# The exchanged halves of a rotation from two 64-row matmuls, in a transformer block on eight cores

## The chip, the cores and the metric

The kernel runs on the 8 NeuronCores of one Trainium2 chip, two dies of four cores. Each core has TensorE (PE, matrix products into PSUM), VectorE (DVE), ScalarE (ACT), GpSimd (POOL) and SyncE (SP, which issues the DMAs). The metric is the device time in microseconds of the slowest of the eight cores.

## What is computed

The reference takes x of 4 batches x 512 tokens x 128 and three steps: a half-weighted feed-forward step, a plain similarity attention, and the feed-forward step again with the same weights.

```
def reference(x, ...):
    x = x + 0.5 * _L0_ffn_ref(_layernorm(x, axis=-1), ...)
    x = x + _L0_attn_ref(_layernorm(x, axis=-1))
    x = x + 0.5 * _L0_ffn_ref(_layernorm(x, axis=-1), ...)
    return x
```

`_L0_ffn_ref` is a latent attention with 16 heads of 8 and causal mask, followed by a mixture of four experts of which the best is taken. In its attention, queries and keys are rotated:

```
        def apply_rope(x):
            ...
            x1, x2 = (x[..., :half], x[..., half:])
            return jnp.concatenate([x1 * cos - x2 * sin, x1 * sin + x2 * cos], axis=-1)
```

A rotation is thus one product with cos and one product of the exchanged halves with sin (its sign in the table), and their sum. Only this step is touched by the change.

## The kernel before

Two cores share a batch. A core computes the first feed-forward step and the similarity attention for all 512 tokens (item 0) and the last feed-forward step for its own 256 tokens (item 1, keys for all 512). Activations stand transposed, features on the 128 partitions and tokens in columns. The columns of the weights for queries and keys are ordered so that all first halves of the heads lie on partitions 0 to 63 and all second halves on 64 to 127. An exchange of halves is an exchange of these two blocks of partitions.

The order of all work is one hand-written string, MERGE, in which each letter takes the next step of a stream: "f" is FRONT (T_X, moments, LATENT, zn, T_Z, K, split_k), "q" is QUERY (norm, T_N or T_OWN, Q, split_q), "g" the gathers PUT_Q and PUT_K, "m" the row maxima, "s" scores, and so on. Every engine runs through the same list and does its part of each step, so each engine's queue is in this order. A step named in capitals is a product on TensorE into one of three PSUM banks, W[0], W[1] and W[2]. The third is one half of the score bank score2 and joins only between ("own", 0, 0) and ("max", 0, LAST). `work_banks` deals out the banks in turn: a step takes the bank that has been idle longest, and TensorE waits until the earlier user has been read (`w_free`). WARM lists, for some steps, how many dummy bf16 matmuls of 512 columns TensorE runs ahead of them (`keep_warm`, L1119), after the wait for the bank and before the wait for the operands; they stand in TensorE's queue like any other work.

The rotation (`rope`, L1346 to L1363) runs on VectorE for K and for Q of each item. It reads the product from its bank: rope_a is the product with cos (128 partitions, L1357). rope_b is two products of 64 partitions with sin, each written to the other half of the partitions (L1360), and then the bank is free. L1363 adds the two. Then `split` takes the leading bits (L1368), ScalarE rounds them (L734), VectorE forms the rest (L1371), and the gathers PUT_Q0 to PUT_K3 (L923) bring the parts to the rows in which the score matmuls read them. ScalarE copies each gather out of its bank (qs, ks), and the row maxima and scores follow (L1142, L1159, L1384).

In item 0 stand around the rotation on TensorE: K and Q (L886, f32, 512 columns each), four dummies, V (L904), nine dummies, PUT_Q0, PUT_K0. In item 1: T_OWN, five dummies, Q (256 columns), T_Z (L881), four dummies, K, PUT_Q0, V, nine dummies, PUT_K0. An f32 matmul is two instructions on TensorE in the trace.

Of the kernel before, what the change touches and what calls it, by code (L numbers as in the profile page):

```python
# [20 lines left out]
ALU = mybir.AluOpType  # L21
# [3 lines left out]
P = 128  # L25
# [105 lines left out]
FRONT = ("T_X", "moments", "LATENT", "zn", "T_Z", "K", ("split_k", 0))  # L131
QUERY = (("norm", "T_N", "Q", ("split_q", 0)), ("norm", "T_OWN", "Q", ("split_q", 0)))
# [90 lines left out]
def work_banks():  # L223
# [25 lines left out]
    ('work', 'CENTER', 0): 2, ('work', 'LATENT', 0): 2, ('work', 'T_Z', 0): 8, ('work', 'LATENT_W', 0): 4,  # L249
    ('work', 'V', 0): 4, ('work', 'PUT_Q0', 0): 9, ('max', 3, 1): 3, ('max', 6, 1): 5,  # L250
    ('work', 'T_MAX2', 0): 21, ('work', 'HIDDEN0', 1): 4, ('work', 'RROW', 1): 15, ('work', 'DOTS0', 1): 4,
    ('work', 'LATENT', 1): 3, ('work', 'T_OWN', 1): 9, ('work', 'Q', 1): 5, ('work', 'K', 1): 4,
    ('work', 'PUT_K0', 1): 9, ('max', 0, 2): 1, ('work', 'T_OUT1', 2): 3, ('work', 'T_O', 2): 3,
    ('work', 'WO', 2): 1, ('work', 'T_X2', 2): 2, ('work', 'LOGIT', 2): 2, ('work', 'T_OH', 2): 4,
    ('work', 'HIDDEN0', 2): 1, ('max', 8, 1): 5, ('max', 10, 1): 4, ('work', 'SUM21', 2): 3,
    ('max', 14, 2): 1, ('score', 3, 1): 1}
# [9 lines left out]
def program(nc, x_in, out, w):  # L266
    ctx = ExitStack()
    with ctx:
# [38 lines left out]
        sin = sb("sin", [P, T])  # L307
# [14 lines left out]
        own_sin = sb("own_sin", [P, OWN])  # L322
# [197 lines left out]
        def _(sp):  # L520
# [7 lines left out]
            for dst, src in ((cos, w["cos"]), (sin, w["sin"]), (minus_at, w["minus_at"])):  # L528
                sp.dma_start(dst[:, :], src).then_inc(tables, 16)
# [1150 lines left out]
```

## Time and profile before

| | us |
|---|---|
| median of 3 runs | 225.76 (225.69 to 225.84) |
| profiled execution, its own time | 227.11 |
| its span on core 0, the slowest | 225.3 |
| spans of the eight cores | 222.3 to 225.3 |
| TensorE matmuls busy (core 0) | 194.9 (87%) |
| VectorE busy | 119.1 (53%) |
| ScalarE busy | 92.4 (41%) |
| GpSimd busy | 48.9 (22%) |

The times of single instructions below are from the profiled execution, on core 0 if no other is named, counted from the start of its span. A row of a timeline gives the start, the duration until the last end of its group, engine, line and operation, and the idle time before it with what ended it. The end of a matmul is modelled and holds a tail that overlaps the next one; where matmuls follow one another, the distance between two starts tells what one costs. PEclk is the granted clock of TensorE as a share of 2.4 GHz.

### The profile page before, as it was taken

To read this page: it belongs to the slowest core of one execution; us is meant where nothing else is said; L and a number is where in the kernel's file an instruction comes from. 1 tells how busy PE (TensorE), PEld (TensorE's weight loads), DVE (VectorE), ACT (ScalarE), POOL (GpSimd) and SP (SyncE) were. 2 spreads that over 40 slices of the span, in tenths; PEclk is the share of its full clock that TensorE was granted. 3 is DMA by queue.
4 is the path that set the end of the run, shared out by engine and by line. 5 is a ranking of instruction groups with operands and counts; after the bars stand their busy time and mean duration, and the time that the engine had idled before them with its cause. 6 is when DMAs were issued, how large, how long until landed. Compare 5 with 4: busy or idle time off the path is not lost.

```text
span 225.3 us, 3755 instructions; the slowest of 8 cores (222.3 to 225.3 us)
## 1 busy us (share of the span) xinstructions
PE 194.9 (87%) x1343; PEld 129.4 (57%) x1353; DVE 119.1 (53%) x455; ACT 92.4 (41%) x166; POOL 48.9 (22%) x123
## 2 busy tenths in 40 slices
PE   3995789959598899999999979798896789998995
PEld 1643346623245556599899636564473456545994
DVE  5259489397996433413531315669598831126100
ACT  3040876000014899555455264123711435422451
POOL 6760004040013255200200110140000437510000
PEclk9999985785769999699999999888866555588888
DMA  2696000000000000000000000000000000000000
GB/s 60 123 251 209 0 3 0 0 0 4 0 0 0 3 0 1 3 3 0 0 3 1 3 0 0 0 0 0 3 0 1 0 3 0 4 0 0 0 3 23
DMA packets 3738, 3.97 MB, mean 18 GB/s; under 512 B 1540, under 2 KB 3208, under 8 KB 3464
## 3 DMA queue, kind: packets, MB, share of 16 engines
q1 hardware_dynamic: 3720, 3.74, 6.4%
q8 instruction: 11, 0.18, 0.3%
q14 instruction: 7, 0.06, 0.1%
HBM read 3.60 MB, written 0.13 MB: 17 GB/s over the span
## 4 chain that ended last, share of the span: by engine, by line
PE 66%; DVE 20%; ACT 6%; issue 4%; POOL 2%; DMA 1%; DVEq 0%; ACTq 0%
PE score L1176 11%; PE work L989 8%; PE work L1119 8%; DVE score L1384 7%; PE score L1159 5%; PE score L1142 3%; PE work L865 3%; PE work L895 3%; PE score L1119 2%; PE work L904 2%; PE work L886 2%; PE work L923 2%; PE work L872 2%; PE work L897 2%; PE work L896 2%
## 5 line engine op out<-in xcount | busy, mean ns | idle before, releaser
L762 ACT ACTIVATE pT<-score 128x768 f32<-128x768 f32 (+2 forms) x40 | 30.7, 849 | 46.0 <-PE score L1159 46.0
L1119 PE MATMUL work<-mask_q,ident_b 128*128 128x512 bf16 x96 | 30.3, 452 | 3.9 <-DVE rope_b_k L1360 2.1
L1176 PE MATMUL score<-w,hid 128*128 128x128 f32 x192 | 31.6, 290 | 0.1
L1384 DVE CUSTOM_DVE_ANT_0 score<-score,mask_q 128x128 f32<-128x128 f32 (+3 forms) x64 | 29.2, 522 | 4.6 <-PE score L1142 4.5
L1176 PEld LDWEIGHTS score<-w,hid 128*128 128x128 f32 x192 | 26.7, 201 | 0.8 <-ACT hid L853 0.5
L853 ACT ACTIVATE hid<-work,b 128x256 f32<-128x256 f32 x38 | 18.0, 475 | 17.3 <-PE work L897 17.3
L632 POOL TENSOR_SCALAR_AFFINE_SELECT pT<-pT 128x256 f32<-128x256 f32 x32 | 12.1, 407 | 53.4 <-ACT pT L762 53.4
L1142 PE MATMUL score<-ks,qs 32*128 32x256 f32 (+3 forms) x96 | 17.8, 507 | 5.6 <-DVE row_max L1384 4.9
L989 PE MATMUL work<-pT,v 128*32 128x256 f32 (+3 forms) x320 | 21.2, 410 | 0.6 <-DVE qs L1406 0.3
L1159 PE MATMUL score<-qs,ks 32*128 32x256 f32 (+3 forms) x160 | 18.7, 375 | 3.4 <-DVE row_max L1384 1.8
L1119 PEld LDWEIGHTS work<-mask_q,ident_b 128*128 128x128 bf16 x101 | 11.1, 117 | 15.5 <-issue 7.9
L1384 DVE CUSTOM_DVE_ANT_0 score<-score,own_mask 128x512 f32<-128x512 f32 (+1 forms) x32 | 16.8, 589 | 5.8 <-PE score L1142 5.7
L652 POOL TENSOR_TENSOR pT<-pT,own_keep 128x128 int32<-128x128 int32 (+1 forms) x24 | 12.4, 549 | 33.2 <-ACT pT L762 33.2
L1159 PEld LDWEIGHTS score<-qs,ks 32*128 32x128 f32 x160 | 13.1, 242 | 10.0 <-issue 4.8
L1142 PEld LDWEIGHTS score<-ks,qs 32*128 32x128 f32 x96 | 8.5, 229 | 14.5 <-DVE row_max L1384 8.6
L989 PEld LDWEIGHTS work<-pT,v 128*32 128x32 f32 x320 | 10.4, 134 | 8.5 <-issue 3.9
L895 PE MATMUL work<-xe,w 128*128 128x256 f32 x38 | 14.4, 379 | 1.0 <-DVE xe_low L1486 0.9
L1384 DVE DVE_READ_ACCUMULATOR2_ANT row_max<- 128x1 f32 x96 | 13.3, 138 | 0.0
L1119 PE MATMUL score<-mask_q,ident_b 128*128 128x512 bf16 x33 | 10.8, 466 | 1.9 <-DVE row_max L1384 1.8
L1486 DVE SCALAR_TENSOR_TENSOR xe<-chosen,n2T_high 128x256 fp32r<-128x256 bf16 x12 | 5.1, 423 | 11.9 <-PE work L897 7.6
L897 PE MATMUL work<-xe,w 128*128 128x256 f32 x38 | 11.0, 291 | 0.0
L896 PE MATMUL work<-xe_low,w 128*128 128x256 f32 x38 | 11.0, 290 | 0.0
(244 smaller groups left out, 301.4 us busy)
## 6 DMA issues: line engine op xcount, KB each, us to landing
hid<-in_W1T SPq DMA_DIRECT2D x1, 1024.0 KB
w<-in_W2T SPq DMA_DIRECT2D x1, 1024.0 KB, 10.6
x_rows<-in_x SPq DMA_DIRECT2D x1, 256.0 KB, 3.0
cos<-in_cos SPq DMA_DIRECT2D x1, 256.0 KB, 4.3
sin<-in_sin SPq DMA_DIRECT2D x1, 256.0 KB, 4.4
own_cos<-in_own_cos SPq DMA_DIRECT2D x1, 128.0 KB, 9.9
own_sin<-in_own_sin SPq DMA_DIRECT2D x1, 128.0 KB, 9.8
pick_own<-in_pick_own SPq DMA_DIRECT2D x1, 128.0 KB, 8.9
```

Source lines behind the costliest of these rows:

```text
L652: ins = pool.tensor_tensor(bits, bits, own_keep[:, 0:n, :].rearrange("p n q -> p (n q)").unsqueeze(1).to_broadcast([P, 2, n * STEP]), ALU. ...
L762: nc.scalar.activation(dst, src, ACT.Exp, scale=SCALE).then_inc(sc_free[i].sem, 1)
L853: nc.scalar.activation(hid[:, c % 4, 0:OWN], W[i][:, 0:OWN], ACT.Relu, bias=b1[:, c:c + 1])\
L895: pe.matmul(bank[:, 0:cols], high, x_high, start=True, stop=False)
L896: pe.matmul(bank[:, 0:cols], high, x_low, start=False, stop=False)
L897: return pe.matmul(bank[:, 0:cols], low, x_high, start=False, stop=True)
L989: last = pe.matmul(bank[32 * j:32 * j + 32, q0:q0 + seen], v[:, col:col + 32], pT[:, g % 2, j, at:at + seen], start=(kt == 0 and g % 2 == ...
L1119: pe.matmul(bank[:, :], ident_b[:, :], mask_q[:, :], start=True, stop=True)
L1142: last = pe.matmul(SC[i][:, j, to:to + cols], q_rows[:, (first + qt) * P:(first + qt + 1) * P], k_rows[:, 0:cols], start=True, stop=True)
L1159: last = pe.matmul(SC[i][:, j, at:at + seen], k_rows[:, k0:k0 + P], q_rows[:, base + q0:base + OWN], start=True, stop=True)
L1176: last = pe.matmul(accum_y[:, t * P:(t + 1) * P], hid[:, c % 4, t * P:(t + 1) * P], w2[:, c, :], start=False, stop=(c == NCH - 1 and t == ...
L1384: ins = V_.tensor_tensor_reduce(SC[i][:, j, to:to + cols], SC[i][:, j, to:to + cols], masks[:, T - cols:T], 1.0, LOWEST, ALU.add, ALU.max, ...
```

## The change

The product of the exchanged halves reads its operand from a bank of its own. Two new steps, KTURN behind each K and QTURN behind each Q, compute it: two matmuls with the same moving operand and one half of the weight's columns each, written to the other half of the partitions. rope_b then is one VectorE product on 128 partitions. The tables of sine are loaded with their halves exchanged, each in two DMAs of 64 rows. The string MERGE gets the four new steps (its rows tell a reader nothing and stand here as one line), WARM keeps the same entries in another order, and the counts on which three waits stand are raised to match the DMAs.

```
-FRONT = ("T_X", "moments", "LATENT", "zn", "T_Z", "K", ("split_k", 0))
-QUERY = (("norm", "T_N", "Q", ("split_q", 0)), ("norm", "T_OWN", "Q", ("split_q", 0)))
+FRONT = ("T_X", "moments", "LATENT", "zn", "T_Z", "K", "KTURN", ("split_k", 0))
+QUERY = (("norm", "T_N", "Q", "QTURN", ("split_q", 0)), ("norm", "T_OWN", "Q", "QTURN", ("split_q", 0)))
...
-ff1fffq650qfq8f7qsgggumggmtgg3tmmsgmsmtmm2mpmmmmmmmmmmmtmmm4tstssttstmttpssttppsstspssttpsscpspcsscp
+ff1fffq650qffqq8f7qsgggumggmtgg3tmmsgmsmtmm2mpmmmmmmmmmmmtmmm4tstssttstmttpssttppsstspssttpsscpspcss
...
-            for dst, src in ((cos, w["cos"]), (sin, w["sin"]), (minus_at, w["minus_at"])):
-                sp.dma_start(dst[:, :], src).then_inc(tables, 16)
+            for dst, src in ((cos[:, :], w["cos"]), (turned_sin[0:P // 2, :], w["sin"][P // 2:P, :]), (turned_sin[P // 2:P, :], w["sin"][0:P // 2, :]),
+                             (minus_at[:, :], w["minus_at"])):
+                sp.dma_start(dst, src).then_inc(tables, 16)
...
+            def turned_product(weight, rhs):
+
+                def emit(bank):
+                    for half in range(2):
+                        h0, h1 = P // 2 * half, P // 2 * (1 - half)
+                        last = pe.matmul(bank[h1:h1 + P // 2, 0:rhs.shape[1]], weight[:, h0:h0 + P // 2], rhs, start=True, stop=True)
+                    return last
+                return emit
...
+                if name == "QTURN":
+                    return turned_product(wq[:, :], own_nT[:, :] if item else nT[:, :])
+                if name == "KTURN":
+                    return turned_product(wk[:, :], znT[:, :])
...
-                V_.tensor_tensor(rope_a[s][:, 0:cols], W[i][:, 0:cols], of_cos[:, :], ALU.mult)
-                for half in range(2):
-                    h0, h1 = 64 * half, 64 - 64 * half
-                    ins = V_.tensor_tensor(rope_b[s][h1:h1 + 64, 0:cols], W[i][h0:h0 + 64, 0:cols], of_sin[h0:h0 + 64, :], ALU.mult)
-                ins.then_inc(w_free[i].sem, 1)
+                V_.tensor_tensor(rope_a[s][:, 0:cols], W[i][:, 0:cols], of_cos[:, :], ALU.mult).then_inc(w_free[i].sem, 1)
+                dve.wait_ge(*filled(item, name + "TURN"))
+                V_.tensor_tensor(rope_b[s][:, 0:cols], W[turn][:, 0:cols], of_sin[:, :], ALU.mult).then_inc(w_free[turn].sem, 1)
                 dve.wait_ge(*read_out(item, name))
+                dve.wait_ge(*read_out(item, name + "TURN"))
```

own_sin becomes own_turned_sin in the same way, with 256 columns.

On TensorE in item 0, from K to PUT_Q0 (work0 and work1 are the banks W[0] and W[1]; mask_q,ident_b are the dummies), before:

```order
L886 MATMUL work0<-znT,wk 128x512
L886 MATMUL work1<-nT,wq 128x512
L1119 MATMUL work0<-mask_q,ident_b 128x512 x4
L904 MATMUL work0<-wv,znT 128x128 x4
L1119 MATMUL work1<-mask_q,ident_b 128x512 x9
L923 MATMUL work1<-parts,put_at_q 128x512 x2
```

and now:

```order
L888 MATMUL work0<-znT,wk 128x512
L907 MATMUL work1<-znT,wk 64x512 x2
L888 MATMUL work0<-nT,wq 128x512
L907 MATMUL work1<-nT,wq 64x512 x2
L1134 MATMUL work0<-mask_q,ident_b 128x512 x4
L915 MATMUL work0<-wv,znT 128x128 x4
L1134 MATMUL work1<-mask_q,ident_b 128x512 x9
L934 MATMUL work1<-parts,put_at_q 128x512 x2
```

Q moves from the second bank to the first, which rope_a of K has to free before, and each turned pair takes the second bank. V and the dummies stand behind QTURN now; the first four wait for rope_a of Q instead of rope_b of K, the nine for rope_b of Q as they did.

On TensorE in item 1, from Q to PUT_K0 (score2 is the bank W[2]), before:

```order
L886 MATMUL work0<-own_nT,wq 128x256
L881 MATMUL score2<-ident,zn 128x128 x4
L1119 MATMUL work1<-mask_q,ident_b 128x512 x4
L886 MATMUL work1<-znT,wk 128x512
L923 MATMUL work0<-parts,put_at_q 128x256 x2
L904 MATMUL score2<-wv,znT 128x128 x4
L1119 MATMUL work1<-mask_q,ident_b 128x512 x9
L923 MATMUL work1<-parts,put_at_k 128x512 x2
```

and now:

```order
L888 MATMUL work0<-own_nT,wq 128x256
L907 MATMUL score2<-own_nT,wq 64x256 x2
L883 MATMUL work1<-ident,zn 128x128 x4
L1134 MATMUL work0<-mask_q,ident_b 128x512 x4
L888 MATMUL work0<-znT,wk 128x512
L907 MATMUL score2<-znT,wk 64x512 x2
L934 MATMUL work1<-parts,put_at_q 128x256 x2
L915 MATMUL work0<-wv,znT 128x128 x4
L1134 MATMUL score2<-mask_q,ident_b 128x512 x9
L934 MATMUL score2<-parts,put_at_k 128x512 x2
```

The two pairs stand ahead of T_Z and ahead of PUT_Q0, and the banks of T_Z, K, PUT_Q0, V and PUT_K0 are dealt anew: V now waits for the bank that rope_a of K frees, the nine dummies for the one that rope_b of K frees (KTURN's; before, K's own).

On VectorE, the rotations of item 0, before:

```order
L1357 TENSOR_TENSOR rope_a_k<-work0,cos 128x512 [waits w_full0,parts_readyk,tables]
L1360 TENSOR_TENSOR rope_b_k<-work0,sin 64x512 x2
L1363 TENSOR_TENSOR rope_a_k<-rope_a_k,rope_b_k 128x512 [waits w_free0]
L1357 TENSOR_TENSOR rope_a_q<-work1,cos 128x512 [waits w_full1,parts_readyq,tables]
L1360 TENSOR_TENSOR rope_b_q<-work1,sin 64x512 x2
L1363 TENSOR_TENSOR rope_a_q<-rope_a_q,rope_b_q 128x512 [waits w_free1]
```

and now:

```order
L1373 TENSOR_TENSOR rope_a_k<-work0,cos 128x512 [waits w_full0,parts_readyk,tables]
L1375 TENSOR_TENSOR rope_b_k<-work1,turned_sin 128x512 [waits w_full1]
L1378 TENSOR_TENSOR rope_a_k<-rope_a_k,rope_b_k 128x512 [waits w_free1,w_free0]
L1373 TENSOR_TENSOR rope_a_q<-work0,cos 128x512 [waits w_full0,parts_readyq,tables]
L1375 TENSOR_TENSOR rope_b_q<-work1,turned_sin 128x512 [waits w_full1]
L1378 TENSOR_TENSOR rope_a_q<-rope_a_q,rope_b_q 128x512 [waits w_free1,w_free0]
```

One instruction of 128 partitions stands for two of 64, with a wait for the pair's bank (w_full1) ahead of it.

## Rows read from the trace of the kernel before

**Rows 1.** Spans of the cores, with mean granted clock of TensorE.

```profile
core 0: 225.3 us, clock 0.830
...
core 5: 222.3 us, clock 0.859
```

**Rows 2.** Chain of waits: start, length in us, what stood on it.

```profile
24.33 0.62 ACT parts L734
...
155.45 0.70 DVE rope_b_k L1360
...
156.46 2.27 PE work L1119 x8
```

**Rows 3.** Timeline of VectorE, item 0: start, duration, instruction.

```profile
16.74 0.69 DVE L1357 TENSOR_TENSOR rope_a_k<-work,cos 128x512 f32<-128x512 f32 x1 [1.33 <-PE work L886]
17.45 1.39 DVE L1360 TENSOR_TENSOR rope_b_k<-work,sin 64x512 f32<-64x512 f32 x2
...
21.72 0.69 DVE L1363 TENSOR_TENSOR rope_a_q<-rope_a_q,rope_b_q 128x512 f32<-128x512 f32 x1
```

**Rows 4.** Timeline of TensorE, item 0.

```profile
15.51 1.10 PE L886 MATMUL work<-znT,wk 128*128 128x512 f32 x2
16.44 1.02 PE L886 MATMUL work<-nT,wq 128*128 128x512 f32 x2
...
21.97 1.89 PE L1119 MATMUL work<-mask_q,ident_b 128*128 128x512 bf16 x8 [1.15 <-DVE rope_b_q L1360]
25.09 0.71 PE L923 MATMUL work<-parts,put_at_q 128*128 128x512 f32 x2 [1.23 <-ACT parts L734]
```

**Rows 5.** Timeline of TensorE, a weighted sum of four 32-wide tiles.

```profile
179.94 1.93 PE L989 MATMUL work<-pT,v 128*32 128x256 f32 x24 [0.28 <-POOL pT L652]
```

**Rows 6.** Stretches: length, busy of PE, PEld, DVE, ACT, POOL; granted clock, DMA share.

```profile
150.50:158.30 7.80, 6.84 (x31) 3.95 (x32) 6.51 (x14) 2.72 (x6) 0.13 (x1) 0.81 0.00 0
180.00:181.90 1.90, 1.90 (x28) 1.13 (x28) 0.62 (x3) 0.00 (x0) 0.62 (x2) 0.50 0.00 0
```

**Rows 7.** Timeline of TensorE, item 1.

```profile
150.58 0.70 PE L886 MATMUL work<-own_nT,wq 128*128 128x256 f32 x2
151.10 0.70 PE L881 MATMUL score<-ident,zn 128*128 128x128 f32 x4
151.63 1.22 PE L1119 MATMUL work<-mask_q,ident_b 128*128 128x512 bf16 x4
152.68 1.23 PE L886 MATMUL work<-znT,wk 128*128 128x512 f32 x2
154.15 0.53 PE L923 MATMUL work<-parts,put_at_q 128*128 128x256 f32 x2 [0.25 <-DVE parts L1371]
154.50 1.24 PE L904 MATMUL score<-wv,znT 128*128 128x128 f32 x8
...
158.34 0.92 PE L923 MATMUL work<-parts,put_at_k 128*128 128x512 f32 x2
159.09 0.44 PE L923 MATMUL work<-parts,put_at_q 128*128 128x256 f32 x2
159.35 0.70 PE L923 MATMUL score<-parts,put_at_k 128*128 128x512 f32 x2
159.88 0.45 PE L1119 MATMUL score<-mask_q,ident_b 128*128 128x512 bf16 x1
...
160.75 0.56 PE L923 MATMUL work<-parts,put_at_q 128*128 128x256 f32 x2
161.13 0.70 PE L923 MATMUL work<-parts,put_at_k 128*128 128x512 f32 x2
161.76 0.97 PE L1142 MATMUL score<-ks,qs 32*128 32x256 f32 x4
```

**Rows 8.** Timeline of SyncE's queue: start and duration of an issue.

```profile
5.88 0.43 SPq L529 DMA_DIRECT2D sin<-in_sin  x1
```

**Rows 9.** DMA issues: KB each, median us from issue to landing.

```profile
minus_at<-in_minus_at SPq DMA_DIRECT2D x1, 0.5 KB, 4.3
```

More of the change, by code:

```diff
@@ L248 @@
 WARM = {
[L249 to L256, printed above, removed]
+    ('work', 'CENTER', 0): 2, ('work', 'LATENT', 0): 2, ('work', 'LATENT_W', 0): 4, ('work', 'PUT_Q0', 0): 9,
+    ('work', 'T_MAX2', 0): 21, ('work', 'T_Z', 0): 8, ('work', 'V', 0): 4, ('max', 10, 1): 4,
+    ('max', 3, 1): 3, ('max', 6, 1): 5, ('max', 8, 1): 5, ('score', 3, 1): 1, ('work', 'DOTS0', 1): 4,
+    ('work', 'HIDDEN0', 1): 4, ('work', 'K', 1): 4, ('work', 'LATENT', 1): 3, ('work', 'PUT_K0', 1): 9,
+    ('work', 'Q', 1): 5, ('work', 'RROW', 1): 15, ('work', 'T_OWN', 1): 9, ('max', 0, 2): 1,
+    ('max', 14, 2): 1, ('work', 'HIDDEN0', 2): 1, ('work', 'LOGIT', 2): 2, ('work', 'SUM21', 2): 3,
+    ('work', 'T_O', 2): 3, ('work', 'T_OH', 2): 4, ('work', 'T_OUT1', 2): 3, ('work', 'T_X2', 2): 2,
+    ('work', 'WO', 2): 1}
 WORK_AT = work_banks()
@@ L306, in program @@
         cos = sb("cos", [P, T])
-        sin = sb("sin", [P, T])
+        turned_sin = sb("turned_sin", [P, T])
         ident = sb("ident", [P, P])
@@ L535, in _ @@
             sp.dma_start(w2[:, :, :], w["W2T"]).then_inc(w2_loaded, 16)
-            for dst, name in ((own_cos[:, :], "own_cos"), (own_sin[:, :], "own_sin"), (pick_own[:, :, :], "pick_own"),
-                              (own_mask[:, T - PER_BATCH * P:T], "own_mask"), (own_seen[:, :], "own_seen")):
-                sp.dma_start(dst, w[name]).then_inc(own_tables, 16)
+            for dst, src in ((own_cos[:, :], w["own_cos"]), (own_turned_sin[0:P // 2, :], w["own_sin"][P // 2:P, :]),
+                             (own_turned_sin[P // 2:P, :], w["own_sin"][0:P // 2, :]), (pick_own[:, :, :], w["pick_own"]),
+                             (own_mask[:, T - PER_BATCH * P:T], w["own_mask"]), (own_seen[:, :], w["own_seen"])):
+                sp.dma_start(dst, src).then_inc(own_tables, 16)
             sp.wait_ge(*y_free.at(N_PASS, 0))
@@ L802, in _ @@
                         if item == g == 0:
-                            act.wait_ge(tables, 48)
+                            act.wait_ge(tables, 16 * 4)
                         act.wait_ge(*filled(item, k))
@@ L1349, in rope @@
                 i, cols = bank_of(item, name), (QUERIES[item], T)[s]
-                of_cos, of_sin = (own_cos, own_sin) if item and s == 0 else (cos, sin)
+                turn = bank_of(item, name + "TURN")
+                of_cos, of_sin = (own_cos, own_turned_sin) if item and s == 0 else (cos, turned_sin)
                 if item == 0:
-                    dve.wait_ge(tables, 48)
+                    dve.wait_ge(tables, 16 * 4)
                 elif s == 0:
-                    dve.wait_ge(own_tables, 16 * 5)
+                    dve.wait_ge(own_tables, 16 * 6)
                 dve.wait_ge(*parts_ready[s].at(item, 0))
                 dve.wait_ge(*filled(item, name))
-                V_.tensor_tensor(rope_a[s][:, 0:cols], W[i][:, 0:cols], of_cos[:, :], ALU.mult)
-                for half in range(2):
-                    h0, h1 = 64 * half, 64 - 64 * half
-                    ins = V_.tensor_tensor(rope_b[s][h1:h1 + 64, 0:cols], W[i][h0:h0 + 64, 0:cols], of_sin[h0:h0 + 64, :], ALU.mult)
-                ins.then_inc(w_free[i].sem, 1)
+                V_.tensor_tensor(rope_a[s][:, 0:cols], W[i][:, 0:cols], of_cos[:, :], ALU.mult).then_inc(w_free[i].sem, 1)
+                dve.wait_ge(*filled(item, name + "TURN"))
+                V_.tensor_tensor(rope_b[s][:, 0:cols], W[turn][:, 0:cols], of_sin[:, :], ALU.mult).then_inc(w_free[turn].sem, 1)
                 dve.wait_ge(*read_out(item, name))
+                dve.wait_ge(*read_out(item, name + "TURN"))
                 V_.tensor_tensor(rope_a[s][:, 0:cols], rope_a[s][:, 0:cols], rope_b[s][:, 0:cols], ALU.add).then_inc(qk_ready[s].sem, 1)
```

12 lines of the change are left out of this document (6 added, 6 removed).

## The prediction

> **What bounds the kernel now.** I read three views, in this order: the spans of the cores, the chain of waits, and the timelines of VectorE and TensorE around the two places where the rotation stands. The cores differ by their clock: core 0 takes 225.3 us at a mean granted clock of 0.830, core 5 222.3 us at 0.859, with the same program [rows 1]. So 0.029 of mean clock goes with 3.0 us; that is the noise in which a small edit stands. The chain of waits goes through both places. In the first (16 to 25 us, item 0) it is a pure VectorE chain: K arrives, all rotation products and splits follow one another, ScalarE rounds the leading part, and only then the gather PUT_Q0 starts at 25.09 [rows 2, 3, 4]. TensorE has idle time there. In the second (150 to 158 us, item 1) the chain leaves VectorE at the end of the second rope_b_k product and ends in the nine dummy matmuls ahead of PUT_K0 [rows 2]: TensorE is almost full there, and whatever is added to it counts. The reader is to see that the same edit meets two different bounds.
>
> **What is removed.** A product on 64 partitions takes as long as one on 128: two halves of 512 columns take 1.39 us, the whole rope_a_k product 0.69 [rows 3]. One whole product in place of two halves saves 0.70 us for each rotation of 512 columns (K and Q of item 0, K of item 1), and from the same rows about half of that, some 0.4 us, for the 256 columns of Q in item 1. The add and the splits stay.
>
> **What is added on TensorE.** Each rotation gets two f32 matmuls over 128 rows that write 64 partitions each. If both run side by side they cost one product of the same width; one after the other, two. No row of the trace has a 64-wide tile. The nearest row is the weighted sum, four tiles of 32: its 24 instructions (8 each of 256, 192 and 64 columns, 4096 in all) take 1.93 us at a clock of 0.50 [rows 5, 6]. Q of item 1, two instructions of 256 columns, starts 0.52 us before what follows it at 0.81 [rows 6, 7]; that is 1.02 ns a column, 1.65 ns at 0.50, and 6.8 us for 4096 columns in a row. So four tiles run 3.5 times faster than in series, and I take full overlap for two. The bounds are one product and two products. The Trainium skill, "TensorEngine Tiling (Array Packing)", section "Available Configurations", lists 128x64 as two tiles, and "Key Properties" lets different tiles run in parallel; no run here shows it yet, and by it the sum stays as it is.
>
> A change of the tile shape costs TensorE something. The gather of 256 columns at 159.09 is followed after 0.26 us by another of the same shape; the one at 160.75, just behind 32-row score matmuls, needs 0.38. The 512-column gather at 159.35 needs 0.53, the one at 161.13, ahead of score matmuls, 0.63 [rows 7]. So a change costs 0.10 to 0.12 us, and each turned pair brings two changes. The bounds are 0 and 0.12 each; I take 0.11 at this clock and 0.10 at full clock.
>
> **First place, item 0.** TensorE: K starts at 15.51, and the next product at 16.44 [rows 4]. KTURN takes that slot, 0.10 later for the change of shape, lasts 1.02 like Q now, and VectorE sees it 0.13 after its end, as it does with K (15.51 + 1.10 against 16.74): 16.44 + 0.10 + 1.02 + 0.13 = 17.69. VectorE would be free at 17.45, so it waits 0.24 (bound 0 to 0.35, without and with a longer weight load like K's own). Then rope_b_k ends at 18.38, the add at 19.1, and rope_a_q begins. Q now goes into the bank that K had, which rope_a_k frees at about 17.5; KTURN has streamed by 17.5 as well, so Q starts near 17.6 and is there at 18.7, ahead of 19.1. QTURN needs the bank of KTURN, free at 18.4; it starts near 18.6 and is seen at 19.75, just ahead of the end of rope_a_q at 19.8. This cover is thin: 0.05 us. The sum is 0.24 - 0.70 - 0.70 = -1.16 us. Behind it on TensorE stand four dummies, V and nine dummies. They wait for rope_a_q (19.8), then run 0.85, 0.93 and 1.92 us (eight dummies are 1.89 with their tail; V has K's 512 columns) to 23.5; PUT_Q0 is wanted at 25.09 - 1.16 = 23.93 [rows 4]. They stay hidden with 0.4 us to spare. ScalarE's rounding at 24.33 hangs on the same splits and moves with them [rows 2]. Downstream every step hangs on this one, so I carry -1.16 us on to 150 us. Bounds: -1.4 (KTURN never late) to -0.8 (QTURN late by 0.25 too, KTURN by 0.35).
>
> **Second place, item 1.** The stream on TensorE from 150.58 to PUT_K0 at 158.34 is, by the distances between starts: Q 0.52, T_Z 0.53, four dummies 1.05, K 1.05 (twice Q; its row says 1.23 with the tail), PUT_Q0 0.35, V 1.05, nine dummies 2.36 (nine quarters of 1.05) [rows 7]. That is 6.91 of 7.76 us: 0.85 us is idle, ahead of PUT_Q0 and of the nine dummies. QTURN adds 0.52, KTURN 1.05, four changes of shape 0.44: 8.92 us. Nothing in the new stream waits any more. Q is seen at 151.4 (150.58 + 0.70 + 0.13) and its bank is free some 0.4 later, before T_Z has streamed at 152.4. From T_Z to K stand the same four dummies as now, so ScalarE's copy of znT fits as it does now. K starts at 153.42, KTURN at 154.58 and is seen at 154.58 + 1.23 + 0.13 = 155.94; rope_b_k ends near 156.6, before V has streamed (157.1). So PUT_K0 starts at 150.58 + 8.92 = 159.50 against 158.34, +1.16 us. VectorE's savings buy nothing here: K itself arrives 0.74 us later, behind QTURN and its changes, and the split parts, ready at most 2.2 us behind rope_b_k as now (156.15 to 158.34), are there by 158.8, ahead of the dummies' end. V has moved into the bank that rope_a_k frees, and the dummies into the bank of KTURN; neither wait ends last. PUT_K0 is what ScalarE's copies and the row maxima wait for, so all of it goes to the end. Bounds: +0.73 (changes of shape free) to +2.7 (tiles in series, 1.57 more).
>
> **Edits with no cost.** Two sine tables come in two halves: two more issues on SyncE, 0.43 us for one [rows 8]. The table behind it, issued near 6.4 us, lands 4.3 us later [rows 9], near 11.2 instead of 10.7, and is wanted at 16.74 [rows 3]. The expert weights and the own tables behind it are wanted after 30 us. Waits on six loads instead of five change nothing. The order of the banks K, V, PUT_K0 and PUT_K1 changes in item 1; ScalarE has read each before its next use by the times above.
>
> **The sum.** -1.16 + 1.16 = 0.0 us. The profiled execution has a span of 225.3 us and took 227.11 us, 1.8 more than its span and 1.35 above the median of the runs shown, 225.76. I apply the difference to the median: 225.8 us.
>
> **Rivals.**
> The second place is cheaper (chance 0.20). If the weight loads hide the changes of shape, it costs +0.73 and the first place gives -1.25: -0.5 us, 225.2 us. For it: an f32 product is two instructions with weight loads that can run ahead. Against: the two pairs of gathers above both show a cost.
> The tiles overlap only in part (0.12). Four tiles took 1.93 us where a quarter of 6.8 is 1.70, 1.13 times as long [rows 5]; I allow twice that excess, 1.26 products for a pair. Then KTURN is 0.24 later, QTURN 0.1 late, and the first place gives -0.8; the second costs 1.16 + 0.26 x 1.57 = 1.57: +0.8 us, 226.6 us. Against: the 1.93 us hold a tail of about 0.2 us, so the excess may be none. The Trainium skill, "TensorE: Matmul & The Clock Gate", section "Measured speedup vs the span model", has three column tiles at 2.38 times one instead of 3, which by estimate is 1.26 for a group too; no row here has three tiles.
> The tiles run in series (0.08): the change then doesn't do what it says. KTURN is seen at 18.6, QTURN at 21.6, which makes the first place +0.6 us; the second costs +2.7. Together +3.3 us, 229.1 us. It decides from the point where the second matmul of a pair starts only as the first ends. This ends on the slow side.
> The clock (0.10). The half-clock stretches fall otherwise on the shifted work of the slowest core; rows 1 show 3.0 us between two phases of it. I allow 1.2 us either way: 224.6 or 227.0 us, even chances.
>
> **How the numbers follow.** The forecast has 0.50, with its own range 225.0 to 226.6. A difference of 0.2%, 0.45 us, is about what a measurement of this kernel can tell from no change. The forecast gives 0.10 faster, 0.30 same, 0.10 slower; the cheap second place 0.14 faster, 0.06 same; the partial overlap 0.12 slower; the series 0.08 slower; the clock 0.05 and 0.05. Together faster 0.29, same 0.36, slower 0.35. The range of 224.7 to 227.3 us leaves out the series, some of the clock and little else.
>
> **What would show it.** In the profile after: VectorE's second product is one instruction of 0.69 us, with idle time of 0.2 us ahead of rope_b_k in item 0 and none ahead of rope_b_q; PUT_Q0 near 23.9. A pair of 64-wide matmuls occupies TensorE for about 1.0 us at full clock, not 2. PUT_K0 of item 1 starts 8.9 us after Q of item 1, not 7.8, with no idle time between. If that distance is under 8.3, the changes of shape are hidden; if it is over 10, the tiles run in series. A granted clock that differs by over 0.01 on the slowest core would make the prediction wrong for a reason outside this sum.

## The result and the profile after

The changed kernel takes 223.09 us, median of 4 runs (222.45 to 223.33), against 225.80 (225.69 to 225.99) before: ratio 0.9881, 95% interval 0.9861 to 0.9902. It is faster by 1.2%; the forecast of 225.8 and the range from 224.7 both miss it. Here and below, a median is of all executions, while ratios and means leave out the slow ones, in which one whole die was over 1% longer than the other at a lower clock. The profiled execution took 222.45 us. Its cores:

```profile
core 2: 219.1 us, clock 0.891
...
core 6: 220.7 us, clock 0.884
core 7: 220.7 us, clock 0.884
```

Against [rows 1] two things changed: the slowest core is 4.6 us earlier, and its clock is 0.884 where it was 0.830. Not all of these 4.6 us are the work of the change: the median fell by 2.7. All rows of after below are of core 7. VectorE in item 0, which answers to [rows 3]:

```profile
16.47 0.69 DVE L1373 TENSOR_TENSOR rope_a_k<-work,cos 128x512 f32<-128x512 f32 x1 [1.33 <-PE work L888]
17.39 0.69 DVE L1375 TENSOR_TENSOR rope_b_k<-work,turned_sin 128x512 f32<-128x512 f32 x1 [0.23 <-PE work L907]
18.19 0.69 DVE L1378 TENSOR_TENSOR rope_a_k<-rope_a_k,rope_b_k 128x512 f32<-128x512 f32 x1
18.80 0.68 DVE L1373 TENSOR_TENSOR rope_a_q<-work,cos 128x512 f32<-128x512 f32 x1
19.46 0.69 DVE L1375 TENSOR_TENSOR rope_b_q<-work,turned_sin 128x512 f32<-128x512 f32 x1
20.25 0.69 DVE L1378 TENSOR_TENSOR rope_a_q<-rope_a_q,rope_b_q 128x512 f32<-128x512 f32 x1
```

One instruction of 0.69 us stands where two took 1.39, with 0.23 us of waiting ahead of it for K and none for Q. TensorE beside it, to [rows 4]:

```profile
15.24 1.10 PE L888 MATMUL work<-znT,wk 128*128 128x512 f32 x2
16.26 1.08 PE L907 MATMUL work<-znT,wk 128*64 128x512 f32 x4
17.27 1.12 PE L888 MATMUL work<-nT,wq 128*128 128x512 f32 x2
18.33 1.08 PE L907 MATMUL work<-nT,wq 128*64 128x512 f32 x4
...
23.62 0.70 PE L934 MATMUL work<-parts,put_at_q 128*128 128x512 f32 x2 [0.21 <-ACT parts L736]
```

The pair (L907, tiles of 128*64) starts 1.02 us behind K, and Q starts 1.01 behind the pair: the two tiles run side by side, at about the price of one product (0.93 from K to Q in [rows 4]). PUT_Q0 stands 8.38 us behind K; before it was 9.58 [rows 4]. TensorE in item 1, to [rows 7]:

```profile
146.66 0.59 PE L888 MATMUL work<-own_nT,wq 128*128 128x256 f32 x2
147.70 0.65 PE L907 MATMUL score<-own_nT,wq 128*64 128x256 f32 x4 [0.45 <-DVE zn L1325]
148.28 0.65 PE L883 MATMUL work<-ident,zn 128*128 128x128 f32 x4
148.77 1.03 PE L1134 MATMUL work<-mask_q,ident_b 128*128 128x512 bf16 x4
149.64 1.12 PE L888 MATMUL work<-znT,wk 128*128 128x512 f32 x2
150.68 1.08 PE L907 MATMUL score<-znT,wk 128*64 128x512 f32 x4
151.69 0.50 PE L934 MATMUL work<-parts,put_at_q 128*128 128x256 f32 x2
...
152.92 2.11 PE L1134 MATMUL score<-mask_q,ident_b 128*128 128x512 bf16 x9
154.68 0.82 PE L934 MATMUL score<-parts,put_at_k 128*128 128x512 f32 x2
```

PUT_K0 stands 8.02 us behind Q, not 8.92 as forecast. The nine dummies take 1.76 us from start to start, where the prediction had 2.36. The stretches say why: length, busy time of PE, PEld, DVE, ACT, POOL, then the granted clock.

```profile
100.00:135.00 35.00, 33.48 (x236) 27.16 (x235) 12.14 (x47) 17.73 (x38) 3.06 (x3) 1.00 0.01 2
140.00:165.00 25.00, 22.41 (x127) 13.25 (x127) 18.38 (x71) 10.18 (x22) 3.54 (x4) 1.00 0.00 1
```

In the profiled execution of before, the clock in item 1 was 0.81 [rows 6]; here it is 1.00. The pages show it over the whole span, in 40 slices and tenths of full speed, before:

```profile
PEclk9999985785769999699999999888866555588888
```

and after:

```profile
PEclk9999995876979999799999999999995555599799
```

The eights from the 26th slice on are gone. That execution was also 1.35 us above its own median. Two questions follow: what the path gives at either level, and where the rest of -2.7 us comes from.

### The profile page after: what moved, and what is told of

Read it like the earlier page. It is cut to its first block, busy times and chain, and to the rows that moved or that the text cites. A ratio compares the mean times of both kernels' runs of the same rounds, so it can differ in the third digit from the quotient of the medians.

```text
span 220.7 us, 3799 instructions; the slowest of 8 cores (219.1 to 220.7 us)
## 1 busy us (share of the span) xinstructions
PE 193.7 (88%) x1369; PEld 125.5 (57%) x1369; DVE 116.4 (53%) x451; ACT 92.5 (42%) x166; POOL 49.1 (22%) x123
## 4 chain that ended last, share of the span: by engine, by line
PE 62%; DVE 23%; ACT 7%; issue 3%; POOL 3%; DMA 1%; DVEq 0%; ACTq 0%; POOLq 0%
PE score L1191 11%; DVE score L1399 10%; PE work L1000 8%; PE score L1174 5%; PE work L1134 5%; PE score L1134 3%; PE work L915 3%; PE score L1157 3%; PE work L897 3%; PE work L888 3%; PE work L867 2%; PE work L874 2%; ACT pT L764 2%; PE work L899 2%; PE work L898 2%
## 5 line engine op out<-in xcount | busy, mean ns | idle before, releaser
L1134 PE MATMUL work<-mask_q,ident_b 128*128 128x512 bf16 x92 | 27.6, 438 | 0.1
L1191 PEld LDWEIGHTS score<-w,hid 128*128 128x128 f32 x192 | 26.2, 197 | 0.9 <-ACT hid L855 0.8
L1000 PE MATMUL work<-pT,v 128*32 128x256 f32 (+3 forms) x320 | 21.8, 420 | 0.6 <-DVE qs L1421 0.3
L1174 PE MATMUL score<-qs,ks 32*128 32x256 f32 (+3 forms) x160 | 18.2, 369 | 4.3 <-DVE row_max L1399 2.9
L1134 PEld LDWEIGHTS work<-mask_q,ident_b 128*128 128x128 bf16 x92 | 10.0, 115 | 10.8 <-issue 4.6
L1134 PE MATMUL score<-mask_q,ident_b 128*128 128x512 bf16 x47 | 14.2, 438 | 1.5 <-DVE row_max L1399 1.5
```

Of the source, the lines that this page charges most:

```text
L1000: last = pe.matmul(bank[32 * j:32 * j + 32, q0:q0 + seen], v[:, col:col + 32], pT[:, g % 2, j, at:at + seen], start=(kt == 0 and g % 2 == ...
L1134: pe.matmul(bank[:, :], ident_b[:, :], mask_q[:, :], start=True, stop=True)
L1174: last = pe.matmul(SC[i][:, j, at:at + seen], k_rows[:, k0:k0 + P], q_rows[:, base + q0:base + OWN], start=True, stop=True)
L1191: last = pe.matmul(accum_y[:, t * P:(t + 1) * P], hid[:, c % 4, t * P:(t + 1) * P], w2[:, c, :], start=False, stop=(c == NCH - 1 and t == ...
```

## The experiments

Two numbers are read from all eight cores of each trace. The **path** is how far K to PUT_Q0 in item 0 and Q to the first row maximum in item 1 have grown or shrunk. The **core mean** is the mean span over all cores and runs, less that of before on the same chip; the time follows the slowest of the eight cores, 1.7 to 1.8 us above its span. The runs of one part below share a chip with their runs of before; the five parts had five chips. A ratio is not the quotient of two medians. In part 1 the runs of before reach down to 222.98 us, their median is 225.63 and their mean 225.2; there a ratio of 0.9907 stands for 2.1 us, where the medians differ by 2.64.

**1. Before once more, and each place alone.** Was the level of 0.81 the kernel's or the execution's? And do the two places add up?

```
-FRONT = (..., "K", "KTURN", ("split_k", 0))
+TURNED = (0,)        # or (1,)
+FRONT = tuple(with_turn(item, (..., "K", ("split_k", 0))) for item in range(2))
...
+                if item not in TURNED:
+                    (the two half products, with a plain sine table)
```

Before:

> The kernel before, run again beside the changed one. In the two profiles the granted clock is 0.81 from 139 us on in the one before (mean of the cores 0.83 to 0.86) and 1.00 there in the changed one (0.88 to 0.89). Theory A, the change itself keeps the clock at 1.00: this run shows 0.81 from about 139 us again, mean clocks of 0.83 to 0.86 and a ratio of 1.000. Theory B, the level belongs to the session or the chip and not to the kernel: this run shows 1.00 after 139 us, or the changed kernel shows 0.81 in its repetition.

Item 0 alone:

> Turned pairs in item 0 alone; item 1 rotates as before, with both sine tables loaded. By the path: PUT_Q0 of item 0 starts 1.16 us earlier, nothing else moves, ratio 0.9949 (224.6 us). If the clock of the tail stays at 1.00 because of what happens in item 0, some 1.5 to 2 us more: 222.6 to 223.1 us. If the clock is kept by item 1, the tail shows 0.81 here.

Item 1 alone:

> Turned pairs in item 1 alone; item 0 rotates as before. By the path: at a clock of 0.81, PUT_K0 of item 1 starts 1.16 us later behind Q of item 1 and the kernel takes 226.9 us; at 1.00 the distance is about 8.0 us instead of 7.76, +0.3 us. If the clock of the tail is kept at 1.00 by what happens in item 0, this run shows 0.81 from 139 us, before its pairs have run, and is slower than before by 0.5 to 1.2 us.

The change:

> The changed kernel again. Theory A: clock 1.00 after 139 us on all cores, mean 0.88 to 0.89, ratio 0.988. Theory B: 0.81 in the tail here, and a time near 225.8 us, as the path alone gives.

Measured against 225.63: before 225.67, ratio 1.0007 (0.998 to 1.0035), granted clock 1.00 in item 1 on all cores, so the 0.81 belonged to that execution and not to the kernel; item 0 alone 223.22, 0.9921 (0.9886 to 0.9956); item 1 alone 224.57, 0.9966 (0.9943 to 0.9989); the change 222.99, 0.9907 (0.9871 to 0.9942). PUT_K0 of before stands 7.77 us behind Q at 1.00 too, the first row maximum 2.11 behind it. The pairs make these 8.02 and 2.23 (before 7.77 and 2.11), together +0.36 and not +1.16. In item 0 every core has 8.38 for 9.58, -1.20. So the path gives -0.84, and the time fell by 2.64. Each place alone beats its path, by 1.2 and 1.4 us in the median, and the two do not add up.

**2. Which cores set the time.** Before once more, for its trace, and three kernels that separate time from work.

> The kernel before once more, for its trace alone. In the runs so far about one core in six has a span of 223.5 to 224.5 us, the others lie below 222.5; the changed kernel has none above 221.9. This trace has eight cores, so with a chance of about three in four one of them is of that slow kind. Theory C: such a core has its half-clock stretches so that one lies on work that the others do at full clock, and all distances at full clock are the same as on the other cores. Its stretch from PUT_Q0 of item 0 to Q of item 1 is then over 125 us (against 121 to 124), or its end over 64.5 us (against 62.0 to 63.6). Rival: the slow core is late in all stretches alike.

Time 226.16. Three cores stand out:

```profile
core 3: 224.4 us, clock 0.877
core 4: 223.4 us, clock 0.861
core 5: 224.0 us, clock 0.869
core 6: 222.3 us, clock 0.877
```

Core 3 in two stretches:

```profile
162.00:168.00 6.00, 6.00 (x25) 4.67 (x26) 5.19 (x22) 1.07 (x2) 0.00 (x0) 0.53 0.01 3
...
204.00:213.00 9.00, 7.87 (x48) 6.86 (x49) 3.23 (x9) 3.47 (x9) 0.00 (x0) 0.81 0.00 0
```

and core 6:

```profile
162.00:168.00 6.00, 6.00 (x26) 4.71 (x24) 4.69 (x20) 1.07 (x2) 0.00 (x0) 0.50 0.00 0
...
204.00:213.00 9.00, 7.95 (x64) 7.33 (x64) 3.45 (x10) 4.43 (x10) 0.00 (x0) 1.00 0.00 0
```

A granted 0.81 over 9 us is here a stretch at half clock (1.2 GHz) within it. Core 3 has one near 163 us and one near 208; core 6 has the first alone. The first row maximum of core 3:

```profile
159.24 0.70 DVE L1384 CUSTOM_DVE_ANT_0 score<-score,own_mask 128x512 f32<-128x512 f32 x1 [2.12 <-PE score L1142]
```

Behind its first row maximum core 3 needs 65.16 us, and core 6 63.57. I call the first a **long end**. The stretch ahead of it also has two kinds: from PUT_Q0 of item 0 to Q of item 1 a core of a kernel with item 0 as before needs 121.2 to 123.0 us, or 123.7 to 124.2, a **long middle** (I had expected over 125). Cores 3, 4 and 5 have both. In the runs of before, 13 to 21 of 100 cores have a span of 223.3 to 224.7 us; one among eight is enough to set the time.

Time without work: item 0 takes one product of 128 partitions for rope_b, without pairs (the exchange of halves of item 0 is left out).

```
+                if item == 0:
+                    ins = V_.tensor_tensor(rope_b[s][:, 0:cols], W[i][:, 0:cols], of_sin[:, :], ALU.mult)
+                for half in range(2 if item else 0):
```

> The kernel before without turned pairs; each rotation of item 0 takes one product on 128 partitions without exchange in place of two on 64 (the exchange of the halves in item 0 is left out). VectorE is 1.39 us shorter and TensorE gets no work. Theory shift: what item 0 alone gave (ratio 0.992, 223.2 us, no core above 223.0 but one) comes from the earlier start of all that follows; then this gives the same or up to 0.2 us more: 222.9 to 223.3 us. Theory fill: the turned pairs themselves keep the clock up later; then this gives the 1.39 us of the path alone: 224.2 us, and cores above 222.1 are still there as the slow kind of before less 1.4.

Measured 224.22 against 225.81, ratio 0.993 (0.9902 to 0.9958). PUT_Q0 came 7.85 us behind K, so the path was -1.73 and not the -1.39 of the expectation. The time fell by 1.59, the core mean by 1.77: the path, and nothing else. The slow group has moved with it, to 222.3 to 222.8 us.

Work without time: before, with dummies in item 1 in the places of the pairs.

```
+    ('work', 'T_Z', 1): 3, ('work', 'PUT_Q0', 1): 5,
```

> The kernel before with eight more dummy matmuls in item 1 where the turned pairs stand (three ahead of T_Z, five ahead of PUT_Q0) and VectorE's work as before. By the path: K comes 0.6 us later and so does PUT_K0, distance from Q about 8.4 instead of 7.77 us, 226.2 us. Theory fill: TensorE's work in this place takes away the half-clock stretch at 163 to 171 us on about half of the cores, and with it the slow kind of core; then it is faster than before in spite of the path: 224.6 to 225.0 us, close to what pairs in item 1 alone gave (224.57). Rival: what item 1 alone gave comes from its rotation; then this is no faster than before.

Measured 225.20, ratio 0.9977 (0.9955 to 0.9999), with a path 0.60 us longer: below the 226.2 of the path, above the 224.6 to 225.0 of the theory. Core 1:

```profile
162.00:168.00 6.00, 4.34 (x30) 2.92 (x28) 5.97 (x24) 1.13 (x2) 0.00 (x0) 1.00 0.01 1
...
204.00:213.00 9.00, 9.00 (x64) 8.94 (x64) 1.52 (x4) 4.18 (x10) 0.00 (x0) 0.81 0.00 0
```

It has the late stretch, which begins behind 203 us, without the one that begins near 160 us. No core of this trace has both, and no core of the five traces with pairs in item 1.

Less work: pairs for K alone in item 1, six dummies for nine ahead of PUT_K0.

```
+TURNED = ((0, "K"), (0, "Q"), (1, "K"))
...
-    ('work', 'PUT_K0', 1): 9
+    ('work', 'PUT_K0', 1): 6
```

> Turned pairs for K and Q of item 0 and for K of item 1; Q of item 1 rotates as before, and six dummies instead of nine stand ahead of PUT_K0 of item 1. By the path: K of item 1 starts 2.40 us behind Q as before (2.98 in the changed kernel), rope_b_k ends 0.65 us earlier than before, PUT_K0 comes 7.1 to 7.3 us behind Q (8.01 in the changed kernel): 0.8 us faster than it, 222.2 us. Theory fill: with less work on TensorE there, the half-clock stretch at 163 us is back on all cores and takes some of it: 222.6 to 223.2 us.

Measured 224.00, 0.9936 (0.9907 to 0.9965). The path is 1.59 us shorter (PUT_K0 7.38 us behind Q), 0.75 more than with the change, and yet the median fell by 1.81 where the change brings 2.4 to 2.6. It missed both expectations. The change ran on other chips, and the intervals of the two ratios overlap (0.9907 for the change), so the smaller gain is not clear of noise by itself; the count of long ends is. Five of eight cores have a long end; core 0:

```profile
162.00:168.00 6.00, 5.34 (x26) 4.17 (x26) 4.19 (x18) 0.60 (x1) 0.00 (x0) 0.64 0.00 1
...
204.00:213.00 9.00, 9.00 (x65) 8.77 (x65) 1.52 (x4) 4.38 (x10) 0.00 (x0) 0.82 0.00 0
```

These three show the part of item 1. By the medians, work without time gains 1.2 us beyond its path, and less work loses, against the change, what its shorter path gives and 0.6 to 0.8 us more. Counted over the traces at full clock: with item 1 as before 13 of 56 cores have a long end (the traces of parts 1, 2 and 5 and one of part 4), with pairs or dummies in those places none of 48, with less work there 5 of 8. That the work starts earlier or later does not do it: with item 1 as before, the path moved by -1.73 leaves 1 of 8 long ends, and moved by +0.66 (held, part 5) 4 of 8. So what the pairs bring in item 1 beyond the path is not VectorE's time but work on TensorE from 147 to 155 us.

**3. The same question for item 0, on a chip that grants 0.81.** Held: the pairs stay in item 0 and 1, rope_b of item 0 is again two products of 64 partitions. Filled: before, with dummies in item 0.

```
-                V_.tensor_tensor(rope_b[s][:, 0:cols], W[turn][:, 0:cols], of_sin[:, :], ALU.mult)...
+                for h0 in (range(0, P, P // (2 if item == 0 else 1))):
+                    ... rope_b[s][h0:h1, 0:cols], W[turn][h0:h1, 0:cols], of_sin[h0:h1, :] ...
```

```
-    ('work', 'PUT_Q0', 0): 9
+    ('work', 'PUT_Q0', 0): 13, ('work', 'Q', 0): 8
```

Held:

> The kernel after, in which the rotations of item 0 take rope_b in two products of 64 partitions again, read from the pair's bank: the pairs stay on TensorE, VectorE's saving is undone. By the path alone PUT_Q0 of item 0 comes 9.6 to 9.8 us behind K (8.38 in the kernel after, 9.58 before), item 1 stays at +0.35, and the time is 226.1 to 226.4. If TensorE's fuller queue changes which half-clock stretches a core gets (theory: fill), spans above 223.5 us, which 1 in 6 cores of the kernel before has, are absent, and the time is 224.2 to 224.9.

Filled:

> The kernel before with dummy matmuls in idle time of TensorE in item 0 and nothing else: 8 ahead of Q (done before VectorE asks for Q) and 13 instead of 9 ahead of PUT_Q0. The path is unchanged: PUT_Q0 9.58 us behind K, time 225.7. Fill: the group of cores above 223.5 us is absent and the time is 224.2 to 224.9. If the pairs bring the extra gain by something other than being work on TensorE, the time stays at 225.7 here and falls in the run with the pairs held.

Nine dummies:

> Like the run with pairs for K alone in item 1, but with 9 dummies ahead of PUT_K0 instead of 6. Path: PUT_K0 0.0 to 0.35 us later behind Q (7.38 with 6 dummies), time 224.0 to 224.4. Fill: fewer cores with 65.1 us behind the first row maximum of item 1 (5 of 8 with 6 dummies), and a time of 223.0 to 223.6 although the path is longer.

Item 0 alone with dummies in item 1:

> Pairs in item 0 alone, and the 3 and 5 dummies ahead of T_Z and PUT_Q0 in item 1 in the places of its pairs. Path: 0.60 us later in item 1 than with pairs in item 0 alone (223.2), 223.8. Fill acts once more if the stretch near 163 us is skipped by more cores: 222.7 to 223.3, as the kernel after (223.0).

On this chip before took 227.11 us, as its first profiled execution had. Nearly all cores were granted 0.81 from about 138 us on, in all kernels. Core 1 of the held kernel, stretches and TensorE in item 1:

```profile
100.00:135.00 35.00, 33.49 (x242) 27.69 (x241) 12.05 (x47) 17.71 (x38) 3.06 (x3) 1.00 0.01 1
140.00:165.00 25.00, 22.81 (x108) 12.62 (x106) 16.11 (x63) 8.86 (x21) 3.54 (x4) 0.80 0.00 1
```

```profile
148.70 0.70 PE L888 MATMUL work<-own_nT,wq 128*128 128x256 f32 x2
149.32 0.75 PE L907 MATMUL score<-own_nT,wq 128*64 128x256 f32 x4
150.01 0.75 PE L883 MATMUL work<-ident,zn 128*128 128x128 f32 x4
...
151.63 1.23 PE L888 MATMUL work<-znT,wk 128*128 128x512 f32 x2
152.79 1.28 PE L907 MATMUL score<-znT,wk 128*64 128x512 f32 x4
154.00 0.56 PE L934 MATMUL work<-parts,put_at_q 128*128 128x256 f32 x2
...
157.59 0.92 PE L934 MATMUL score<-parts,put_at_k 128*128 128x512 f32 x2
```

PUT_K0 stands 8.89 us behind Q, with no idle time between: the 8.92 of the prediction. Item 1 of this kernel is that of the change. The second place costs +1.13 us at 0.81, and +0.36 at 1.00, where TensorE had idle time to give. In item 0 PUT_Q0 came 10.24 us behind K, not 9.6 to 9.8: the add behind rope_b_q stood idle for 0.52 us, for which I had no term.

| at 0.81, before 227.11 | time | ratio | path | core mean |
|---|---|---|---|---|
| held | 230.27 | 1.0115 (1.0083 to 1.0147) | +1.79 | +2.25 |
| filled | 227.19 | 0.9998 (0.9979 to 1.0018) | 0 | -0.25 |
| K alone, nine dummies | 225.82 | 0.9943 (0.9925 to 0.9962) | -0.91 | -1.73 |
| item 0, dummies in item 1 | 226.44 | 0.9987 (0.9969 to 1.0005) | -0.23 | -0.59 |

K alone with nine dummies is faster, by its ratio 1.3 us for a path of 0.91. Item 0 with dummies in item 1 can't be told from before, and neither can dummies alone; the held one is slower by 3.16 us in the median for a path of 1.79 (two of its cores need over 66 us behind the first row maximum, the others 64.1). All four expectations were worked out for 1.00, and those of a gain from work alone, for held and filled, missed. In the run with nine dummies cores 2 and 3 stayed at 1.00 through item 1 and took 7.44 us from Q to PUT_K0, the other six at 0.81 took 8.05: both levels occur in one execution.

**4. The change and its halves again, and dummies at full clock.**

> The kernel after once more, beside before. The path depends on the level that the chip grants from about 138 us on. If it grants 1.00 there: item 0 -1.20, item 1 +0.25 to PUT_K0 and +0.11 to the first row maximum, sum -0.84, and the measured 223.0 against 225.7 again (-2.7: 1.8 more than the path, by the theory that fewer cores meet both a long middle and a long end). If it grants 0.81: item 0 -1.20, item 1 +1.13 (8.89 in place of 7.76, as the run with held pairs has it), sum -0.07: 226.6 to 227.3 against 227.1, ratio 0.998 to 1.001, which is what the prediction said.

> Pairs in item 0 alone, again. At 1.00: 223.2 against 225.7 as before (-2.4, path -1.20). At 0.81: path -1.20 and nothing else, 225.6 to 226.1 against 227.1.

> Pairs in item 1 alone, again. At 1.00: 224.6 against 225.7 (path +0.35). At 0.81: path +1.13, 227.9 to 228.5 against 227.1, slower. If the time falls in this state too, TensorE's extra work itself brings something.

> The kernel before with dummies in idle time of TensorE in item 0 alone. At 0.81 it left the time as it was (227.19 against 227.11). At 1.00: by the path 225.7; by the theory that a fuller TensorE there removes the group of cores above 223.5 us, 224.2 to 224.9.

The chip granted 1.00, so the case at 0.81 stays untried for the change itself. Against 225.63: the change 223.22, 0.9908 (0.9874 to 0.9943); item 0 alone 223.67, 0.9928 (0.9898 to 0.9957); item 1 alone 224.59, 0.9962 (0.9939 to 0.9986); dummies in item 0 225.57, 1.0002 (0.9975 to 1.0029). The first three repeat. The last says that dummies in TensorE's idle time in item 0 bring nothing.

**5. Pairs without their saving, and the saving with dummies.** The held kernel with pairs in item 0 only; and the kernel without the exchange in item 0 (left out again), with 5 dummies ahead of Q and 12 ahead of PUT_Q0.

> Pairs in item 0 alone, with rope_b there in two VectorE products of 64 partitions, item 1 as before. At 1.00 after 138 us, 20 of 40 cores of kernels with the plain rotation in item 0 take over 123.6 us from PUT_Q0 of item 0 to Q of item 1, and 4 of 48 with pairs there; this run shows whether TensorE's work brings that or the earlier end. Path: +0.66 (10.24 us from K to PUT_Q0, as the run with held pairs has it): 226.3 against 225.7. If the pairs' work on TensorE makes long middles rare: 1 or 0 cores of 8, and 225.0 to 225.6. On a chip at 0.81: 227.6 to 227.9 against 227.1 by the path.

> Item 0 without the exchange (one product of 128 partitions for rope_b, no pairs; it leaves the exchange out), with 5 dummies ahead of Q and 12 instead of 9 ahead of PUT_Q0. Path: -1.73 (7.85 us from K to PUT_Q0), 224.0 to 224.2 against 225.7 as without these dummies. If an earlier end together with a fuller TensorE makes long middles rare: none or 1 of 8 cores over 123.6 us, and 222.6 to 223.4. On a chip at 0.81: 225.2 to 225.5 against 227.1.

Against 225.64: held 225.73, 1.0017 (0.999 to 1.0044), core mean +0.62 for a path of +0.66; earlier with dummies 223.79, 0.9919 (0.9886 to 0.9952), core mean -1.77 for a path of -1.73. Two of eight cores have a long middle in each. In neither is there a gain beyond the path in the core mean, so the theories of a fuller TensorE in item 0 (225.0 to 225.6, and 222.6 to 223.4) missed.

All runs at full clock, in us against before on the same chip, the time by medians:

| | path | core mean | time |
|---|---|---|---|
| the change (two chips) | -0.84 | -1.58, -1.23 | -2.64, -2.41 |
| pairs in item 0 (two chips) | -1.20 | -1.69, -1.47 | -2.41, -1.96 |
| pairs in item 1 (two chips) | +0.36 | -0.21, -0.10 | -1.06, -1.04 |
| item 0 without exchange | -1.73 | -1.77 | -1.59 |
| the same with dummies | -1.73 | -1.77 | -1.85 |
| dummies in item 1 | +0.60 | +0.16 | -0.61 |
| K alone in item 1, six dummies | -1.59 | -2.03 | -1.81 |
| dummies in item 0 | 0 | +0.08 | -0.06 |
| pairs in item 0, held | +0.66 | +0.62 | +0.09 |

The row of the change, read across, is the answer to where -2.7 us come from: 0.84 is the path; 0.4 to 0.7 is what the mean core gains beyond it, with a mean granted clock of 0.887 for 0.882 and 0.885 for 0.882; the last 1.1 to 1.2 is that the slow group is gone. Of these, 0.6 to 0.8 stand in the means, as the slowest core is 1.9 us above the mean core before and 1.1 to 1.3 after; the other 0.4 are there because the median of before lies above its mean and that of after does not. No core of after was over 222.1 us. For item 1 the cause is shown by the kernels of part 2. For item 0 the cause of what goes beyond the path stays open. With pairs and their saving 4 of 48 cores have a middle over 123.6 us (mean 122.45), with item 0 as before 20 of 40 (mean 122.98). The earlier end alone, the same with dummies, and the pairs with VectorE held have 2 of 8 each, with means of 122.97, 122.85 and 123.02, and dummies alone did not move the time. None of these shows the 0.3 to 0.5 us that the pairs with their saving bring beyond the path; it may take both, and eight cores in a trace are few.

No version here has a lower median than the change at full clock, though K alone in item 1 with six dummies has the lower core mean. At 0.81 the one with K alone and nine dummies was fastest, but the change was not run beside it, nor this one at full clock.

## Why the prediction was wrong, point by point

**What was right.** A product on 64 partitions costs a whole one: 0.69 for 1.39. Full overlap of the two tiles, which no row showed, holds: 1.01 us for a pair of 512 columns in item 0 and in item 1, a change of shape included. The Trainium skill, "TensorEngine Tiling (Array Packing)", section "Key Properties", lets different tiles run in parallel, and by that the trace agrees. The rivals of a partial overlap and of series fall. KTURN was seen 2.15 us behind K where 2.18 was forecast, VectorE waited 0.23 for 0.24, rope_b_q did not wait, and the dummies stayed hidden: the first place gave -1.20 for -1.16. That it came out so close is in part luck. In before the add started 1.42 us behind rope_b (core 0):

```profile
18.87 0.69 DVE L1363 TENSOR_TENSOR rope_a_k<-rope_a_k,rope_b_k 128x512 f32<-128x512 f32 x1
...
20.30 1.39 DVE L1360 TENSOR_TENSOR rope_b_q<-work,sin 64x512 f32<-64x512 f32 x2
```

In after it starts 0.80 and 0.79 behind, so a whole product saved 0.62 and 0.63 each, not 0.70. What made up for it, some 0.16 in all, is that rope_a_q and rope_b_q now start closer behind what stands ahead of them, which the sum did not have. The divided loads of the tables delayed nothing, as rope_a_k waits for TensorE as before. The changes of shape are there at 0.81: the pair starts 0.62 us behind Q, and T_Z 0.69 behind the pair, where a bare product of 256 columns took 0.52 [rows 7]. At 1.00 K in item 0 takes 1.02 to the start of its pair, where it took 0.93 to the start of Q [rows 4], the pair 1.01 to the start of Q, and Q 1.06 to the start of its own pair: 0.08 to 0.13 more each.

**The first step that failed: the second place, item 1, +1.16 us.** It measured +0.36. Its working is right for the trace that I read, and a kernel at 0.81 confirmed it at 8.89 us. But that trace was of an execution whose clock in item 1 the timed runs very likely did not have (before takes 225.6 to 225.8 us on chips that grant 1.00, and 227.11 on the one that grants 0.81): 227.11 us against 225.76 was the sign, and I took the 1.35 us off the sum as a constant instead of asking what was 1.35 us slower. At 1.00 TensorE's stream from Q to PUT_K0 in before is shorter than the chain through VectorE, which takes 7.77. QTURN pushes K back by 0.58 us, and 0.33 comes back between K and PUT_K0 (5.04 us for 5.37): KTURN's 1.01 falls into idle time, as the nine dummies had waited 0.78 us for rope_b_k (trace of before in part 2, core 3):

```profile
149.36 0.59 PE L886 MATMUL work<-own_nT,wq 128*128 128x256 f32 x2
150.40 0.66 PE L881 MATMUL score<-ident,zn 128*128 128x128 f32 x4 [0.44 <-DVE zn L1310]
...
151.75 1.11 PE L886 MATMUL work<-znT,wk 128*128 128x512 f32 x2
...
155.12 2.12 PE L1119 MATMUL work<-mask_q,ident_b 128*128 128x512 bf16 x9 [0.78 <-DVE rope_b_k L1360]
157.12 0.71 PE L923 MATMUL work<-parts,put_at_k 128*128 128x512 f32 x2
```

In after nothing on TensorE is idle from QTURN to PUT_K0, as forecast, but at 1.00 this full stream, with a wait of 0.45 us for zn ahead of QTURN, is 8.02 us long. So the term is +0.36 (0.25 to PUT_K0, 0.11 to the first row maximum), and the sum of the path -0.84: 225.0 us. The rival of a cheaper second place had the right side, 225.2, for another reason: it counted on free changes of shape, and those are paid. The sign that the prediction gave for them, a distance under 8.3 us, was met by 8.02 and would have misled: it held for a clock of 0.81 alone.

**The second step that failed, and by size the larger: the sum carried the path to the end at the clock of before.** It put at nothing what the change does to the cores' clocks; measured, that is 1.6 to 1.8 of the 2.4 to 2.6 us. The first place arrives at 150 us, but not alone: the time between depends on how often a core falls to half clock. This I had as the rival of the clock, with 1.2 us either way at even chances. It was mis-sized in kind. A change does not only draw a new lot for the slowest core, it changes how often a core draws badly, and the slowest of eight turns that into 1 us and more. Work on TensorE is the cause in item 1; what it is in item 0 stays open. The prediction's own test, a clock that differs by over 0.01 on the slowest core, was met: 0.884 for 0.830.

**The range** had its lower end at 224.7. With the right term, 225.0, and the 1.2 us that I allowed for the clock it would have reached 223.8, which is still above 223.09: both the term and the size of the clock's part were missing.

## What to carry to other kernels

Before a profile is used for a sum, its own time is held against the median of the runs, and a difference of half a per cent is looked for in the clock of the stretches: a step that is bound by TensorE at one level can be bound by another engine at the other, and then has two prices (+1.13 us at 0.81 and +0.36 at 1.00 here). Where eight cores set the time by their slowest, each edit has two effects, one on the path of every core and one on how many cores meet a bad combination; the mean span of the cores, taken over all runs, tells them apart. An exchange of partition halves that costs VectorE two half products is cheaper as a pair of 64-wide matmuls where TensorE's idle time covers the pair and the pair holds nothing else up (item 0, -1.20 us). That TensorE waits for VectorE somewhere is not enough: in item 1 at 1.00 it waited 0.78 us, and the path still grew by 0.36, as QTURN stands ahead of K.

## What was unexpected of the hardware

On four of the five chips of the experiments every core was granted 1.00 from 100 to 155 us, whichever kernel ran; on the fifth nearly all had 0.81 from about 138 us on, and before took 227.11 us there instead of 225.6 to 225.8. The Trainium skill, "TensorE: Matmul & The Clock Gate", section "Seeing it yourself", has a limit of 13/16 that takes a whole die once three of its cores run dense matmuls. The 0.81 on the fifth chip agrees with it. Two things do not, and here the measurement decides: four chips never showed it with eight busy cores (TensorE 95% busy from 100 to 135 us), and in one execution cores 2 and 3 of a die stayed at 1.00 beside cores 0 and 1 at 0.81.

Eight dummies of work (3 and 5, a path 0.60 us longer) made the kernel 0.6 us faster at full clock (ratio 0.9977, just clear of 1), by keeping the stretches near 163 and 208 us from falling on one core. Three dummies fewer and no pair for Q, a path 0.75 us shorter than that of the change, gave 0.6 to 0.8 us less gain in the median, with ratios whose intervals overlap.
